# Eight fused attention stages: one block instead of five, later weights loaded earlier, bias sums opened by rounded products

### Which function is being tuned?

```python
x = L0(x, ctx, mask)            # 32 query heads, 8 key heads; out projection, residual, layer norm
for layer in (1, 2):            # 16 heads of width 128 over ctx, one learned key and value
    x = x + attention(layer_norm(x), ctx) @ wo + bo
x = x + gelu(layer_norm(x) @ w_fc1 + b_fc1) @ w_fc2 + b_fc2
x = x + alpha * (softmax(x@w_q.T @ (ctx@w_k.T).T / 16) @ (ctx@w_v.T)) @ w_o.T     # one head
a = latent_attention(x, [ctx, x], mask)   # 16 heads of width 16, keys and values of 512 rows
out = gelu(rmsnorm(a @ out_w + out_b + x) * w @ mlp_w1 + mlp_b1) @ mlp_w2 + mlp_b2 + x
```

### What was edited?

All stages become one block, and a stage's program on an engine simply follows the one before; tiles and banks of later stages lie where those of earlier ones were. Norms take epsilon as a bias of the square root (a small step of VectorE falls away), turn tile by tile and scale one chunk on ScalarE and one on VectorE. The single head's context products move: the keys' part ahead of the MLP's norm, the values' part between its scores. The latent attention's early values become a job of its loop. The last projection is made transposed, and its norm sums squares by a product with a constant tile. Five waits hold unread products (5 and 3 at MLP1, 3 in the latent attention, 3 and 9 at the last MLP). Weights of later stages are loaded after pairs 1, 3, 5, 7 and 9 (before: after 11 and 12). A wide layer's output sum is opened by two fp32r products with the split bias (before: one float32 product).

```diff
+        ins.then_inc(self.var_ready, 1)
+        dve.wait_ge(self.sd_ready, r + 1)
+        nc.vector.reciprocal(self.rstd[:, :], self.sd[:, :]).then_inc(self.rstd_ready, 1)
+        dve.wait_ge(self.rstd_ready, r + 1)
+        for t in range(NT):
+            nc.vector.tensor_scalar(self.xn[:, t, :], X[:, t, :], mv[:, t, 0:1], self.rstd[:, t:t + 1],
+                                    ALU.subtract, ALU.mult).then_inc(self.tile_normed, 1)
...
+    def second_chunk(self, dve):
+        dve.wait_ge(self.transposed, KC * (self.round + 1))
+        self.nc.vector.tensor_scalar(self.hT[:, 1, :], self.ps[:, 1, 0:S], self.scale[:, 1:2], self.offset[:, 1:2],
+                                     ALU.mult, ALU.add).then_inc(self.hT_done, 1)
...
-        for c in range(KC):
-            for t in range(self.nt):
-                if c == 0:
-                    pe.wait_ge(self.tile_normed, t + 1)
+        for t in range(NT):
+            pe.wait_ge(self.tile_normed, NT * self.round + t + 1)
+            for c in range(KC):
                 ins = self.nc.tensor.transpose(self.ps[:, c, t * P:(t + 1) * P], self.xn[:, t, c * P:(c + 1) * P],
                                                self.ident)
-            ins.then_inc(self.transposed, 1)
+                if t == NT - 1:
+                    ins.then_inc(self.transposed, 1)
...
-        nc.scalar.activation(self.sd[:, :], self.ms[:, :], ACT.Sqrt).then_inc(self.sd_ready, 1)
+        act.wait_ge(self.var_ready, self.round + 1)
+        nc.scalar.activation(self.sd[:, :], self.mv[:, :, 1], ACT.Sqrt, bias=self.eps).then_inc(self.sd_ready, 1)
...
+class ProjectedRms:
+    def tensor(self, pe):
+        for d in range(KC):
+            pe.wait_ge(self.ready, d + 1)
+            for c in range(KC):
+                ins = self.nc.tensor.matmul(self.ps[:, c, 0:P], self.wo[:, d, c * P:(c + 1) * P], self.inT[:, d, :],
+                                            start=(d == 0), stop=(d == KC - 1))
+                if d == KC - 1:
+                    ins.then_inc(self.projected, 1)
+        unread(self.nc, 3, self.ps_sum, self.ident)
+        pe.wait_ge(self.share_ready, 1)
         for c in range(KC):
-            act.wait_ge(self.transposed, c + 1)
-            scaled(self.hT[:, c, :], c).then_inc(self.hT_ready, 1)
+            pe.wait_ge(self.squared, c + 1)
+            ins = self.nc.tensor.matmul(self.ps_sum[:, 0:P], self.share[:, :], self.squares[:, c, :], start=(c == 0),
+                                        stop=(c == KC - 1))
+        ins.then_inc(self.summed, 1)
+    def scalar(self, act):
+        self.nc.scalar.activation(self.unused[:, 0:1], self.ident[:, 0:1], ACT.Sqrt)
+        act.wait_ge(self.summed, 1)
+        self.nc.scalar.activation(self.sd[:, :], self.ps_sum[:, 0:P], ACT.Sqrt, bias=self.eps
+                                  ).then_inc(self.sd_ready, 1)
+        self.nc.scalar.activation(self.unused[:, 1:2], self.ident[:, 0:1], self.next_func)
+    def vector(self, dve):
+        nc = self.nc
+        for c in range(KC):
+            dve.wait_ge(self.projected, c + 1)
+            nc.vector.scalar_tensor_tensor(out=self.x[:, c, :], in0=self.ps[:, c, 0:P], scalar=self.bo[:, c:c + 1],
+                                           in1=self.residualT[:, c, 0:P], op0=ALU.add, op1=ALU.add
+                                           ).then_inc(self.added, 1)
+            dve.wait_ge(self.added, c + 1)
+            nc.vector.tensor_tensor(self.squares[:, c, :], self.x[:, c, :], self.x[:, c, :], ALU.mult
+                                    ).then_inc(self.squared, 1)
+        dve.wait_ge(self.sd_ready, 1)
+        nc.vector.reciprocal(self.rstd[:, :], self.sd[:, :]).then_inc(self.rstd_ready, 1)
+        dve.wait_ge(self.rstd_ready, 1)
+        for c in range(KC):
+            nc.vector.scalar_tensor_tensor(out=self.hT[:, c, :], in0=self.x[:, c, :], scalar=self.scale[:, c:c + 1],
+                                           in1=self.rstd[:, :], op0=ALU.mult, op1=ALU.mult).then_inc(self.hT_done, 1)
...
 class EarlyKeys:
...
+    def tensor(self, pe, f):
+        if f == 0:
+            pe.wait_ge(*self.load)
+        for c in range(KC):
+            ins = self.nc.tensor.matmul(self.banks[:, f, 0:S], self.wk[:, c, f * P:(f + 1) * P],
+                                        self.cT[:, c, :], start=(c == 0), stop=(c == KC - 1))
         ins.then_inc(self.projected, 1)
+    def scalar(self, act, f):
+        act.wait_ge(self.projected, f + 1)
+        self.nc.scalar.activation(self.parts[:, f, 0, 0:S], self.banks[:, f, 0:S], ACT.Identity,
+                                  bias=self.bk[:, f:f + 1]).then_inc(self.high_done, 1)
+    def vector(self, dve, f):
+        dve.wait_ge(self.high_done, f + 1)
+        self.nc.vector.scalar_tensor_tensor(
+            out=self.parts[:, f, 1, 0:S], in0=self.banks[:, f, 0:S], scalar=self.bk[:, f:f + 1],
+            in1=self.parts[:, f, 0, 0:S].bitcast(F32), op0=ALU.add, op1=ALU.subtract).then_inc(self.taken, 1)
...
+            ("v", 1, 0, C0, "dve", 1), ("ks", 1, 2, C1, "act", 1), ("v", 0, 0, C0, "dve", 2),
+            ("ks", 1, 3, C1, "act", 2)]
...
+        for job in jobs_at(-2):
+            if job == FIRST_STACK:
+                unread(nc, 3, psS[:, 0], ident)
+            make(job)
...
+        unread(nc, fills[0], self.psH[:, 0], self.normed.ident)
+        self.normed.tensor(pe)
+        unread(nc, fills[1], self.psH[:, 0], self.normed.ident)
+        pe.wait_ge(w.w1_in, 16)
+        pe.wait_ge(w.w2_in, 16)
+        pe.wait_ge(*self.normed.hT_ready(KC))
...
+        dve.wait_ge(self.addend_ready, 1)
+        for t in range(nt):
+            dve.wait_ge(self.done, t + 1)
+            nc.vector.tensor_tensor(self.target[:, t, :], self.psO[t][:, 0:D], self.addend[:, t, :], ALU.add
+                                    ).then_inc(self.added, 1)
...
+    def split_bias(self, pool):
+        nc, s = self.nc, self.s
+        pool.wait_ge(self.bo_in, 32)
+        nc.gpsimd.memset(self.ones[:, :].bitcast(F32), 1.0).then_inc(s.bo_split, 1)
+        nc.gpsimd.tensor_copy(self.bo_parts[:, 0], self.bo).then_inc(s.bo_split, 1)
+        pool.wait_ge(s.bo_split, 2)
+        nc.gpsimd.tensor_tensor(self.bo_parts[:, 1], self.bo, self.bo_parts[:, 0].bitcast(F32), ALU.subtract
+                                ).then_inc(s.bo_split, 1)
...
-                pe.wait_ge(self.bo_in, 32)
-                nc.tensor.matmul(psO, self.ones, self.bo[:, layer * D:(layer + 1) * D].unsqueeze(1)
-                                 .broadcast_to([1, NT, D]), start=True, stop=False)
+                pe.wait_ge(s.bo_split, 3)
+                for part in range(2):
+                    nc.tensor.matmul(psO, self.ones[:, :], self.bo_parts[:, part, layer * D:(layer + 1) * D].unsqueeze(1)
+                                     .broadcast_to([1, NT, D]), start=(part == 0), stop=False)
...
-        unread(nc, 4, psS[:, 0], self.ident)
+        self.single.join_keys(pe, psT)
...
+class SingleHead:
...
+        for t in range(NT):
+            pe.wait_ge((self.first_copied, self.second_copied)[t], 1)
+            for c in range(KC):
+                ins = nc.tensor.matmul(banks[:, self.SCORES + t, 0:S], xT[:, c, t * P:(t + 1) * P],
+                                       context.left[:, c, :], start=(c == 0), stop=(c == KC - 1))
+            ins.then_inc(self.scored, 1)
+        context.join_values(pe, banks[:, self.RIGHT], 0)
+        turn(0)
+        turn(1)
+        context.join_values(pe, banks[:, self.RIGHT + 1], 1)
+        for st in range(NT):
+            pe.wait_ge(context.right_ready, st + 1)
+            for t in range(NT):
+                pe.wait_ge(self.pt_ready, t + 1)
+                ins = nc.tensor.matmul(banks[:, self.ANSWER + t, 0:D], self.PT[:, st, t * P:(t + 1) * P],
+                                       context.right[:, st, :], start=(st == 0), stop=(st == NT - 1))
+                if st == NT - 1:
+                    ins.then_inc(self.answered, 1)
+        self.early.tensor(pe, 0)
+        for t in range(NT):
+            pe.wait_ge(self.added, t + 1)
+            turn_x(t)
+        self.early.tensor(pe, 1)
...
-        loads_beside = {11: [load_latent], 12: [load_single, mlp1_w.load]}
+        loads_beside = {1: [load_latent], 3: [load_single], 5: [load_latent_rest], 7: [mlp1_w.load_first],
+                        9: [mlp1_w.load_second]}
...
             @block.tensor
             def _(pe):
                 grouped.tensor(pe)
                 wide.tensor(pe)
+                mlp1.tensor(pe, [(one.copied, 2)], (5, 3))
+                single.tensor(pe)
+                latent.tensor(pe)
+                mlp3.tensor(pe, [], (0, 9))
             @block.scalar
             def _(act):
                 grouped.scalar(act)
                 wide.scalar(act)
+                mlp1.scalar(act, one.take_left)
+                single.scalar(act)
+                latent.scalar(act)
+                mlp3.scalar(act)
             @block.vector
             def _(dve):
```

(188 more changed lines are left out.)

1033 lines of the change are left out of this document (401 added, 632 removed).

### What did one profiled run look like?

The page is one execution under the profiler, slowest core; times in us unless marked ns, Lnnn a source line. Parts: engine busy times, 40 slices in busy tenths (PEclk is TensorE's granted clock), DMA queues, the critical chain, the costliest instruction groups (busy, mean ns, idle before and its releaser), DMA issues. The chain is left out here.

```text
span 318.0 us, 6747 instructions; the slowest of 8 cores (315.9 to 318.0 us)
## 1 busy us (share of the span) xinstructions
PE 288.7 (91%) x2364; PEld 257.9 (81%) x2364; DVE 211.7 (67%) x578; ACT 199.0 (63%) x538; POOL 152.7 (48%) x198
## 2 busy tenths in 40 slices
PE   7889998988999999999889999979998997988776
PEld 7667776777989999999777999979987876765575
DVE  0499999488877877875787787768541034879330
ACT  8599999456666676664667567656443251587262
POOL 8365960756866778877166687373600022000000
PEclk9999999999999999999999999999999999999999
DMA  5799368045765777675446756991300001500000
GB/s 143 172 351 313 122 190 240 27 142 151 187 177 182 224 185 181 208 215 155 146 92 221 203 132 161 324 308 51 134 1 2 0 0 28 238 0 2 2 1 16
DMA packets 10514, 44.75 MB, mean 141 GB/s; under 512 B 1137, under 2 KB 2161, under 8 KB 9202
## 3 DMA queue, kind: packets, MB, share of 16 engines
q1 hardware_dynamic: 7890, 30.17, 31.4%
q0 software_dynamic: 2448, 13.63, 15.3%
q10 hardware_dynamic: 144, 0.52, 0.6%
HBM read 44.19 MB, written 0.13 MB: 139 GB/s over the span
## 5 line engine op out<-in xcount | busy, mean ns | idle before, releaser
L1808 ACT ACTIVATE banks<-banks,wide_nmax 128x257 f32<-128x257 f32 x64 | 28.4, 444 | 43.1 <-DVE wide_nmax L1898 43.1
L1402 POOL TENSOR_TENSOR wide_qkv<-wide_qkv_full,wide_qkv 128x768 fp32r<-128x768 f32 x22 | 40.0, 1845 | 3.1 <-DMA wide_qkv<-in_qkv 2.9
L1561 POOL TENSOR_TENSOR shared<-wide_v_full,shared 128x512 fp32r<-128x512 f32 x16 | 20.6, 1290 | 29.2 <-ACT shared L1801 29.2
L1687 PE MATMUL banks<-shared 128*128 128x258 f32 x192 | 29.8, 286 | 4.3 <-DVE wide_Pr L1908 2.6
L980 ACT ACTIVATE gqa_Sm<-gqa_Sm,gqa_nmax 128x256 f32<-128x256 f32 x64 | 31.9, 503 | 1.5 <-DVE gqa_nmax L1094 1.3
L1712 PE MATMUL banks<-shared 128*128 128x256 f32 x192 | 30.3, 294 | 0.0
L1687 PEld LDWEIGHTS banks<-shared 128*128 128x128 f32 x192 | 25.4, 189 | 5.4 <-DVE wide_Pr L1908 3.1
L1908 DVE TENSOR_SCALAR wide_Pr<-banks,wide_rec 128x256 f32<-128x256 f32 x64 | 28.1, 480 | 1.1
L1729 PE MATMUL banks<-wide_wo,wide_ctxT 128*128 128x256 f32 x192 | 26.0, 283 | 0.8 <-DVE wide_ctxT L1919 0.8
L1898 DVE TENSOR_REDUCE wide_nmax<-banks 128x1 f32<-128x257 f32 x64 | 24.4, 418 | 3.4 <-PE banks L1687 3.3
L1729 PEld LDWEIGHTS banks<-wide_wo,wide_ctxT 128*128 128x128 f32 x192 | 23.8, 188 | 2.8 <-issue 1.5
(11 more groups left out here) (259 smaller groups left out, 739.7 us busy)
## 6 DMA issues: line engine op xcount, KB each, us to landing
wide_qkv_full<-in_qkv SPq DMA_DIRECT2D x16, 768.0 KB, 5.4
wide_qkv<-in_qkv POOLq DMA_DIRECT2D x11, 768.0 KB, 6.1
wide_wo_full<-in_wo SPq DMA_DIRECT2D x16, 256.0 KB, 4.6
wide_qkv_last<-in_qkv POOLq DMA_DIRECT2D x5, 768.0 KB, 5.6
value_rows<-in_bv SPq DMA_DIRECT2D x2, 1024.0 KB, 12.2
learned_value_rows<-in_bias_v SPq DMA_DIRECT2D x2, 1024.0 KB, 16.0
mlp_w<-in_w_fc SPq DMA_DIRECT2D x2, 1024.0 KB, 13.2
mlp_w<-in_mlp_w SPq DMA_DIRECT2D x2, 1024.0 KB, 8.4
```

Source lines behind the costliest of these rows:

```text
L1402: pool.tensor_tensor(self.qkv[g % self.QKV_RING][:, 1, piece], self.qkv_full[:, g % 2, piece], self.qkv[g % self.QKV_RING][:, 0, piece].bi ...
L1687: ins = nc.tensor.matmul(psS[:, n % RING, 0:self.KW], qk[:, h % QK, x, qt * P:(qt + 1) * P], qk[:, h % QK, y, S:S + self.KW], start=(x, y) ...
L1808: nc.scalar.activation(psS[:, n % RING, 0:self.KS], psS[:, n % RING, 0:self.KS], ACT.Exp, bias=self.nmax[:, n % 4:n % 4 + 1], accum_out=se ...
```

### What were the times without the change?

| what | before |
|---|---|
| time, median of 3 (lowest to highest) | 319.9 us (319.17 to 320.15) |
| the profiled execution: its time, its span | 320.08 us, 318.0 us |
| spans of the cores | 315.9 to 318.0 us |
| TensorE busy | 288.7 us, 91% |
| VectorE, ScalarE, GpSimd busy | 211.7, 199.0, 152.7 us |
| from HBM | 44.19 MB |

### What did the forecast say?

TensorE was taken to bound the wide layers and both MLPs, waiting for other engines at four block boundaries in the tail. Gains 2.0 + 3.4 - 1.5 + 1.6 + 1.5 + 0.4 = 7.4, less 0.5, gave 313.0 us, range 310.0 to 316.5.

### What happened to the run time?

The kernel now needs 1.7% less time.

The changed kernel takes 314.5 us (median; before 320.0): the ratio is 0.9829, 95% interval 0.9805 to 0.9853, 5.5 us less. The prediction was 313.0, range 310.0 to 316.5. Its profiled execution spans 312.8 us on the slowest core, against 318.0 before. Single executions above 340 us, of either kernel, showed a granted TensorE clock of 0.82 to 0.94 on four cores and are in no ratio.

The account below looks back on a forecast made before the run.

Parts of the forecast that it names:

- From the last wide sum to the first product of MLP1: Joint between wide layers and MLP1: 5.7 us before, put at 3.7 without the boundary, 2.0 us gained.
- from MLP1's sum to the first product of the latent attention: Joint from MLP1 to latent attention: 12.4 us before, about 9 with X added in halves and no boundaries, 3.4 gained.
- The value products inside the latent loop: Early value products become one more job of the latent attention's loop: 1.5 us charged as a loss.
- From the latent attention to the last MLP: Joint before the last MLP: 5.6 us before, about 4.2 with transposed projection and TensorE's sum of squares, 1.4 gained.
- Rounded openings of the wide sums: Wide layers: four records of 0.64 us become two rounded products a layer, estimated 0.25 each, 1.5 us gained.
- Epsilon as a bias of the square root: Wide norms: epsilon as a bias saves about 0.2 us in each, 0.4 us gained.
- Transfers moved forward: Later weights loaded earlier, in pairs 1 to 9 of the wide part: 0.5 us taken off the gain.
- the way to the other side: Pairs 1 to 9: each of five loads delays its pair's weights 1.7 us, 8.5 lost, 321.5 us; slower 0.09.

### Why was the prediction right in direction and 1.5 us short?

**The main cause.** The changed kernel takes 314.5 us, the kernel before 320.0, and the removed block boundaries are the gain. With the one block cut into five again, and every program as the change wrote it, the kernel takes 319.5 us against 319.4 before in the same sessions, ratio 0.9998 (0.9974 to 1.0022): 5.0 of the 5.5 us are gone. Everything else of the change together brings nothing net while the boundaries stand: the job added to the latent loop takes 1.8 us, the wide layers give 0.1 to 0.2 on cores that did not wait for weights, and part of the rewriting, such as work laid beside the path, pays only without a boundary. The other way round, one block with the old programs, was not run. An estimate from the rows before (core 6), from the last write that the next stage needs to its first step, is 0.55 us at MLP1 (235.15 to 235.70), 0.4 at the single head (255.67 to 256.06), 1.1 at the latent attention (266.24 to 267.37) and 0.3 at the last norm (302.25 to 302.58), 2.4 in all. So by this estimate the two parts of the change need each other for the 5 us.

**From the last wide sum to the first product of MLP1, 2.0 us forecast, and from MLP1's sum to the first product of the latent attention, 3.4.** Right in size: 2.07, and 0.44 + 2.80 = 3.24. Each was read as what the stretch takes without the boundary, with the table load hidden and the halves overlapped. The reason was seen too narrowly, though: ahead of the run with five blocks I priced the boundaries alone at 2.5 to 3.2 us, and putting them back cost 5.0. The missing part is that a boundary makes the next stage wait for every engine's last work, needed or not: with five blocks, the norm of MLP1 starts 1.0 us after the end of a context product that it doesn't use, and the latent attention 1.9 us after its input is complete.

The square root's table load is a smaller example. In one block it starts at 232.58, under the last wide products; with five blocks it starts with the statistics and ends at 236.66, 0.2 us after the variance is ready. The Trainium skill, "ScalarE: Activation LUTs", section "What ACT_TABLE_LOAD costs", gives about 1283 ns for the load and about 1380 ns for a drain. The trace agrees on the load (1.28 us); a drain does not show, as the load starts 0.01 us after the copy ahead of it ends and the function behind it starts 0.02 us after the load.

**The value products inside the latent loop, 1.5 us charged.** Right in kind, 1.8 measured between the two kernels. Without that job (the values of the context rows left out) the loop falls from 36.4 to 34.4 us, about the old length (34.6), so neither the early keys nor the unread products cost anything there that shows.

**From the latent attention to the last MLP, 1.4 forecast, 1.05 measured.** Mis-sized: the reciprocal, until then of one number a row (0.16 us), is of 128 a row in the transposed norm, and takes 0.95 us on the path. That it is what the estimate missed is read from the rows; a shorter one was not tried.

**Rounded openings of the wide sums, 1.5 forecast; the mis-sized term.** I added the durations of four records of 0.64 us and put 0.25 us, for which no row stood, on each rounded product. Float32 records overlap: from the first to the product behind them an opening took 1.05 us, and the two rounded products take 0.66. With the float32 opening put back the stretch behind it grew by 0.4 us in each layer, so the pair is worth 0.8. Hardly any of it reached the time. From opening to sum the first layer is still 59.3 us, as before the change, and the second 59.7, as before on the cores that did not wait for weights. In the first, the same products behind the opening take 0.4 us longer over 58 us in every variant of the changed kernel (mean 282 instead of 278 ns for those that read the high part of the normed X). Tiles lie elsewhere now; whether that is the reason wasn't tried.

**Epsilon as a bias of the square root, 0.4 forecast in two wide norms.** Failed in size: the step that went (0.17 us) was followed by a square root that is 0.1 us longer with a bias operand (0.28 to 0.30 instead of 0.20 us), and in the first wide norm ScalarE came to it later anyway. Up to the first opening 0.1 us is lost, from the sum of X to the second opening 0.2 us is gained: 0.1 is left.

**Transfers moved forward, 0.5 taken off, and the way to the other side (five loads that each hold up a pair's weights, 321.5 us).** Neither came. Over the pairs in question the page before shows DMA 4 to 7 tenths busy, where I had read 6 to 7, and from its opening to the sum of X the first layer kept its 59.3 us on all cores. In the profile of the changed kernel TensorE of core 2 waited 0.5 us for weights near 151 us; with the same early loads no core did so in the four other variants. In the profile before, the late loads made TensorE wait up to 1.7 us for the second layer's weights, which is gone. In the changed kernel late loads bring back 0.4 us on two cores, and the time stays (314.2 us), so what this is worth in the measured 5.5 us is not settled.

**Where luck helped.** For openings, epsilon and transfers together the sum had 1.5 + 0.4 - 0.5 = 1.4 us. The two profiled cores show 2.1 in the wide layers, but nearly all of it is the vanished wait for weights, which the prediction had with the other sign; openings and epsilon brought 0.1 to 0.2.

**What I didn't see.** The last sum comes 0.35 us later after the last product (below). Between the 6.9 forecast and the 5.2 of the two profiled spans lie then 0.6 up to the second sum of X, about 0.35 each at the loop, the projection and the last sum, and 0.1 at MLP1 and the single head.

**The unread products** (fills of TensorE's waits) had no worth in my sum, and are needed: without them the kernel takes 317.0 us (315.2 to 318.3), and the granted clock is 0.50 for some microseconds at the start of one MLP or of both on six of eight cores. The Trainium skill, "TensorE: Matmul & The Clock Gate", section "What's actually happening", says that "the default state is throttled, and activity releases the throttle". The trace agrees, with 0.50 after TensorE was busy for 0.99 us of 2.50, and 1.00 on every core from 232 to 309 us where the fills stand. The busy time ahead of MLP1 does not tell which cores fall, though: without the fills cores 1 and 4 were both busy for 0.98 us of the same 2.50, and only core 4 fell.

### What carries over to other kernels?

Price a boundary between blocks not by the idle time that it shows itself but by all that the slowest engine still does ahead of it; without the boundary, work can be laid beside the path. Take durations of pipelined products from start to start, not as a sum of records. A wait of TensorE that gets shorter may still need its fill: look at the granted clock behind it on every core, not on one.

### What did the runs show of the hardware that was not expected?

VectorE starts the last sum 0.44 us after TensorE's last product in the changed kernel, on all eight cores, where it was 0.09 before; the profile names nothing that it waits for. The end of the chain of waits after (core 1; start us, us, what):

```profile
309.87 0.40 issue
310.26 0.42 DVE answer L1274
```

The same without the context values in the latent loop (core 3):

```profile
306.94 0.04 issue
306.99 0.43 DVE answer L1274
```

The 0.40 us are gone there, with two VectorE instructions fewer ahead, and with five blocks too. They stay (0.40 to 0.41 on all cores) in the three variants that leave VectorE's program as it is: without unread products, with the float32 opening, with late loads. That points to where the instruction stands in the program; the cause stays open.

The granted clock differs between cores that run the same program with the same data sizes: without the unread products four cores fell to 0.50 in MLP1, three in the last MLP (one of them in both), and two in neither.
